# Moving the residual and layer norm behind the first attention between the last half steps of the previous pair's experts

**Profiler page.** How to read it: one execution, slowest core, us unless ns; L and a number is a source line. 1 busy time by engine, 2 the same in 40 slices (tenths; PEclk the granted TensorE clock), 3 DMA queues, 4 the chain that set the end, 5 groups by cost and what they waited for, 6 DMA issues and landing times.

```text
span 1312.3 us, 17245 instructions
## 1 busy us (share of the span) xinstructions
PE 1045.0 (80%) x6500; PEld 619.3 (47%) x6500; DVE 765.8 (58%) x1569; ACT 545.9 (42%) x1060; POOL 228.1 (17%) x248
## 2 busy tenths in 40 slices
PE   3877878866996888885799688777679878788788
PEld 3444646544342564653444356554434336556332
DVE  3646374365765737446585564745467564663566
ACT  3363454433443455433254436433325344634222
POOL 3013041220001305022000321312100041322100
PEclk9598989885997998987699799898779989998889
DMA  9020000001121000000012000000101200000021
GB/s 244 21 34 1 1 0 1 1 0 35 50 54 36 1 1 0 1 1 20 23 50 53 28 1 0 2 0 0 35 24 51 42 8 1 0 1 1 0 83 56
DMA packets 60866, 31.68 MB, mean 24 GB/s; under 512 B 38189, under 2 KB 51184, under 8 KB 60784
## 3 DMA queue, kind: packets, MB, share of 16 engines
q1 hardware_dynamic: 59684, 30.42, 8.6%
q10 hardware_dynamic: 972, 0.16, 0.1%
q0 software_dynamic: 128, 0.01, 0.0%
HBM read 28.02 MB, written 2.36 MB: 23 GB/s over the span
## 4 chain that ended last, share of the span: by engine, by line
PE 62%; DVE 24%; ACT 8%; issue 4%; DMA 1%; ACTq 0%; POOL 0%; DVEq 0%; SPq 0%
PE bank L843 5%; PE bank L1113 4%; PE bank L941 4%; PE bank L1106 4%; PE bank L1117 3%; PE bank L1012 3%; PE bank L901 3%; PE bank L927 3%; PE bank L766 2%; PE bank L972 2%; PE bank L631 2%; PE bank L723 2%; PE bank L942 2%; PE bank L751 2%; DVE mx L1721 2%
## 5 line engine op out<-in xcount | busy, mean ns | idle before, releaser
L573 POOL TENSOR_TENSOR arena<-arena,rot 128x256 f32<-128x256 f32 x64 | 51.0, 797 | 611.7 <-ACT arena L1309 611.7
L843 PE MATMUL bank<-w_qkv,hT 128*128 128x512 f32 x192 | 104.0, 688 | 24.4 <-DVE hT L1618 21.8
L1912 DVE SCALAR_TENSOR_TENSOR arena<-bank,vcol,wb 128x512 f32<-128x512 f32 x64 | 48.1, 751 | 87.2 <-ACT arena L1434 59.8
L1261 ACT ACTIVATE PT<-bank 128x512 f32<-128x512 f32 x128 | 69.5, 595 | 64.6 <-PE bank L751 64.3
L1592 DVE TENSOR_REDUCE mx<-bank 128x2 f32<-128x512 f32 x128 | 81.9, 684 | 13.4 <-PE bank L723 13.3
L1434 ACT ACTIVATE arena<-bank,vhalf 128x512 f32<-128x512 f32 (+1 forms) x68 | 46.7, 687 | 101.7 <-PE bank L1106 101.6
L1113 PE MATMUL bank<-nT,w_u 128*128 128x512 f32 x128 | 75.4, 673 | 4.5 <-DVE arena L1926 4.5
L1721 DVE TENSOR_REDUCE mx<-bank 128x2 f32<-128x384 f32 (+1 forms) x96 | 53.3, 597 | 41.7 <-PE bank L901 41.7
L1309 ACT ACTIVATE arena<-bank 128x512 f32<-128x512 f32 x64 | 37.9, 593 | 94.1 <-PE bank L843 94.0
L843 PEld LDWEIGHTS bank<-w_qkv,hT 128*128 128x128 f32 x192 | 40.8, 222 | 74.8 <-issue 54.8
L1366 ACT ACTIVATE PT<-bank 128x320 f32<-128x320 f32 x128 | 48.8, 433 | 64.9 <-PE bank L927 64.9
(11 more groups left out here) (229 smaller groups left out, 2226.1 us busy)
## 6 DMA issues: line engine op xcount, KB each, us to landing
wb<-w_dram SPq DMA_DIRECT2D x128, 128.0 KB, 2.9
w_qkv<-in_L_ffn_wqkv SPq DMA_DIRECT2D x2, 768.0 KB
x_tok<-in_x SPq DMA_DIRECT2D x4, 256.0 KB, 3.1
c_tok<-in_ctx SPq DMA_DIRECT2D x4, 256.0 KB, 3.8
order_dram<-att SPq DMA_DIRECT2D x16, 64.0 KB, 4.1
x_tok<-order_dram SPq DMA_DIRECT2D x8, 128.0 KB, 2.1
out<-o_out SPq DMA_DIRECT2D x4, 256.0 KB, 2.3
w<-in_L_ffn_w SPq DMA_DIRECT2D x2, 341.0 KB
```

What stands on the lines that cost most here:

```text
L573: nc.gpsimd.tensor_tensor(qk_s[:, m, :, 0:h2], qk[:, m, :, h2:LD], tab[:, :, 0:h2].to_broadcast([128, LH, h2]), ALU.mult)
L843: mm(bank[proj[n % 6]][:, :], hT[:, :, :].rearrange("p b n -> p (b n)")[:, 128 * t:128 * t + 128], w_qkv[:, l, INNER * part:INNER * part + ...
L1261: A(PT[:, n % 4, :, :].rearrange("p a b -> p (a b)"), bank[5 + n % 2][:, :], ACT.Exp, scale=float(DH) ** -0.5).then_inc(s_a_exp, 1)
```

**Starting point.**

| what | value |
| --- | --- |
| time, median of 3 runs | 1314.02 us (1313.04 to 1314.56) |
| time of the profiled execution, and its span | 1314.08 us, 1312.3 us |
| busy: TensorE, VectorE, ScalarE, GpSimd | 80%, 58%, 42%, 17% |
| mean granted TensorE clock | 0.894 of full speed |
| the chain that ended last | PE 62%, DVE 24%, ACT 8%, issue 4%, DMA 1% |
| issue to landing of `x_tok<-order_dram` (8 DMAs of 128 KB) | 2.1 us median |
| 384.00 to 390.00: PE busy, granted clock | 5.50 us, 1.00 |
| 390.00 to 402.00 | 10.53 us, 1.00 |
| 402.00 to 408.40 | 3.46 us, 0.84 |
| 408.40 to 416.40 | 7.95 us, 0.70 |
| 416.40 to 423.60 | 1.40 us, 0.75 |
| 423.60 to 428.00 | 4.37 us, 0.63 |

**Task.**

```python
x = x + tanh(g_xattn[0]) * _L0_xattn_ref(_layernorm(x), ctx_1024, ctx_1024, Wq, Wk, Wv)
x = x + tanh(g_ffn[0])   * _L0_ffn_ref(_layernorm(x), ...)      # two local layers
x = x + tanh(g_xattn[1]) * _L1_xattn_ref(_layernorm(x), ctx_1024, ctx_1024, ...)
x = x + tanh(g_ffn[1])   * _L1_ffn_ref(_layernorm(x), ...)      # experts

def _L0_ffn_ref(x, ...):
    def _layer(x, wqkv, ...):
        h = shift_token(x)
        qkv = h @ wqkv
        ...
```

**Change tried.** In the first attention of a turn, both batches' result, residual, centring, squares and variances are issued between the last half steps of the experts instead of behind them (batch 0) and between the projections (batch 1). The norm's Ln and Exp on ScalarE stand behind the last Tanh and one table load; the normalisation of both batches on VectorE stands ahead of the last half step. The addition of the experts' result (`final`) comes after both norms on VectorE, and its transposes (`final_turned`) stand behind the projection of tile 0 on TensorE. Batch 1 uses bank 6 instead of bank 1. SyncE's program is unchanged. `squared`, `norm_act`, `centre_pe`, `var_pe` and `normal` themselves are unchanged.

```diff
--- before.py
+++ after.py
@@ -782,7 +782,7 @@
 
                     pe.wait_ge((s_order_read0, s_order_read1)[bb], of((s_order_read0, s_order_read1)[bb], 16))
                     for t in range(TPB * bb, TPB * bb + TPB):
-                        last = tr(bank[3 - 2 * bb][:, 128 * t:128 * t + 128], x_tok[:, t, :], ident)
+                        last = tr(bank[3 + 3 * bb][:, 128 * t:128 * t + 128], x_tok[:, t, :], ident)
                     last.then_inc(s_a_result_turned, 1)
 
                 def attention(before):
@@ -825,17 +825,26 @@
                         if s == 10:
                             back_A(0)
                     back_A(1)
+                    experts(27)
+                    result_A(0)
+                    experts(29)
+                    centre_pe(xT, 0, 3, s_stream, NB + 1)
+                    experts(30)
+                    var_pe(1, 0, 3)
+                    experts(31)
+                    result_A(1)
+                    experts(33)
+                    centre_pe(xT, 1, 6, s_stream, NB + 2)
+                    experts(34)
+                    var_pe(1, 1, 6)
                     experts(STEPS)
-                    result_A(0)
-                    centre_pe(xT, 0, 3, s_stream, NB + 1)
-                    var_pe(1, 0, 3)
-                    if before:
-                        before["final_turned"]()
-
-                def project(l, t):
+
+                def project(l, t, before=None):
                     pe.wait_ge(s_shifted, of(s_shifted, 2 * NB * l + t // TPB + 1))
                     for part in range(3):
                         n = 3 * t + part
+                        if n == 5 and before:
+                            before["final_copied"]()
                         if n >= 6:
                             pe.wait_ge(s_l_projection_out, of(s_l_projection_out, l * 3 * T + n - 5))
                             if part < 2:
@@ -863,14 +872,11 @@
                     pe.wait_ge(s_local_weights, 16 * len(local_loads))
                     for l in range(LAYERS):
                         for t in range(0 if l == 0 else 1, T - 1):
-                            if l == 0 and t == 1 and before:
-                                before["final_copied"]()
-                            if l == 0 and t == TPB:
-
-                                result_A(1)
-                                centre_pe(xT, 1, 1, s_stream, NB + 2)
-                                var_pe(1, 1, 1)
-                            project(l, t)
+                            if l == 0 and t == 1:
+                                pe.wait_ge(s_normal, of(s_normal, NB + 2))
+                                if before:
+                                    before["final_turned"]()
+                            project(l, t, before if l == 0 else None)
 
                         def turned(m):
 
@@ -1277,14 +1283,15 @@
                     experts(9 + PAIRS_A)
                     act.wait_ge(s_a_values, of(s_a_values, PAIRS_A))
                     A(osum[:, T - 1, :], bank[7][:, 0:256], ACT.Copy).then_inc(s_a_sums_out, 1)
-                    experts(STEPS)
+                    experts(29)
+                    squared(1, 0, 3)
+                    experts(33)
                     log_exp()
-                    squared(1, 0, 3)
                     norm_act(1, 0, 3)
-                    if before:
-                        before["final_stored"]()
-
-                def local():
+                    squared(1, 1, 6)
+                    norm_act(1, 1, 6)
+
+                def local(before):
 
                     for l in range(LAYERS):
                         def inverse(t):
@@ -1341,12 +1348,10 @@
                         projected(0)
                         if l:
                             log_exp()
+                        elif before:
+                            before["final_stored"]()
                         projected(1)
-                        if l == 0:
-                            squared(1, 1, 1)
                         inverse(0)
-                        if l == 0:
-                            norm_act(1, 1, 1)
                         projected(2)
                         inverse(1)
                         for bb in range(NB):
@@ -1461,7 +1466,7 @@
                 before = turns[i - 1] if i else None
                 turns[i]["front"](before)
                 turns[i]["attention"](before)
-                turns[i]["local"]()
+                turns[i]["local"](before)
                 turns[i]["linear"](turns[i + 1] if i + 1 < TURNS else None)
             last = turns[TURNS - 1]
             last["fill"](2)
@@ -1620,11 +1625,11 @@
                 def stream_A(bb):
 
                     dve.wait_ge(s_a_result_turned, of(s_a_result_turned, bb + 1))
-                    V.scalar_tensor_tensor(out=xT[:, cols(bb)], in0=bank[3 - 2 * bb][:, cols(bb)], scalar=tg[:, 0:1],
+                    V.scalar_tensor_tensor(out=xT[:, cols(bb)], in0=bank[3 + 3 * bb][:, cols(bb)], scalar=tg[:, 0:1],
                                            in1=xT[:, cols(bb)], op0=ALU.mult, op1=ALU.add).then_inc(s_stream, 1)
 
                 def normal_A(bb):
-                    normal(1, bb, 3 - 2 * bb, fT)
+                    normal(1, bb, 3 + 3 * bb, fT)
                     dve.wait_ge(s_normal, of(s_normal, NB + bb + 1))
                     shifted(bb)
 
@@ -1662,11 +1667,16 @@
                         if s == 10:
                             quotient_A(0)
                     quotient_A(1)
+                    experts(29)
+                    stream_A(0)
+                    experts(32)
+                    stream_A(1)
+                    experts(34)
+                    normal_A(0)
+                    normal_A(1)
                     experts(STEPS)
                     if before:
                         before["final"]()
-                    stream_A(0)
-                    normal_A(0)
 
                 def layer_added(l, b):
 
@@ -1741,14 +1751,9 @@
                             layer_added(l - 1, 1)
                         rotated(1)
                         rotated(2)
-                        if l == 0:
-
-                            stream_A(1)
                         scaled(0, l)
                         scaled(1, l)
                         rotated(3)
-                        if l == 0:
-                            normal_A(1)
                         scaled(2, l)
                         scaled(3, l)
 
```

**Effect.** Change in run time: +0.47%.

The changed kernel takes 1321.08 us (median of 5 runs, 1318.69 to 1321.29) beside 1314.07 us (1313.04 to 1315.45) for the kernel before on the same chip: a ratio of 1.0047, 95% interval 1.0034 to 1.0061. It is 0.5% slower; the forecast was 1303 us and faster. The profiled span is 1318.9 us beside 1312.3 us.

The account below looks back on a forecast made before the run. The prediction took one serial chain at a time, over TensorE's products and projections, the norms and VectorE's scaling, as the bound. Gains of 3 x 3 + 3 = 12 us, less a little for later stages, gave 1303 us, range 1295 to 1314.

Parts of the forecast that it names:

- The wait: 5.9 us a turn: Turns 1 to 3, TensorE at batch 0's transposes: a new 5.9 us stall until the read lands at 395.8.
- Another 4.0 us between the half steps, so that the first projection comes 4.6 us later: Centrings, variances and waits for VectorE and ScalarE add 4.0 us; the first projection starts at 413.0 instead of 408.44.
- The low clock takes back 2.6 us at worst: Behind the stall TensorE drops to 1.2 GHz; three products at double time take back 2.6 us at worst.
- From the first projection to the end of tile 1's scaling, 13.3 us instead of 22.7 us: With norm 1 already done, VectorE's rotations and scalings need about 13.3 us, not 22.7; scaling ends 4.9 us earlier.
- Turns 1 to 3 gain 3 us each: Scaling ends 4.9 us earlier; with the low clock's cost, a gain of 3 us was taken in each turn.
- Later stages absorb "a little": From the 12 us sum, a little is taken off for what later stages absorb, giving 1303 us.
- Turn 0 gains 3 to 4 us: No experts; projections wait for batch 1's read, start near 92.7; scaling ends near 105.6 instead of 109.75, gaining 3 to 4 us.
- The strongest way to slower: Low clock over all remaining half steps, products at double time; turns 1 to 3 lose 3 us each: 1320 us; slower 0.15.

**Why the prediction was wrong.**

**The cause of the measured time.** The change put the transposes of batch 0's result, in TensorE's program, four half steps ahead of the landing of their data, and the products behind them came only after them. In turns 1 to 3 TensorE stands idle for 5.9, 5.8 and 5.7 us before these transposes, and goes on at 1.2 GHz. With the same interleaving but the transposes taken from a tile that was ready (which leaves out the reordering of the heads), so that there is no wait, the kernel took 1290.28 us; with the real data and the transposes four half steps later it took 1289.77 us. The changed kernel took 1321.08 us. So the order of a few lines on one engine is the whole difference between 0.5% slower and 1.8% faster.

The forecast had this wait, at its right length. It was wrong in what it set against the wait and behind it. Counted at the last scaling of tile 1, it gave turns 0 to 3 together 12 us, and took about 1 us off for later stages. The traces show 5.0 us there, 7.0 us short. The stretch from there to the last maximum of batch 0 then takes 9.7 us, 8.7 us more than allowed, and 1.9 us are lost elsewhere. Together these are the 17.6 us between the gain of 11 us that was forecast and the loss of 6.6 us between the spans.

Step by step:

- *The wait: 5.9 us a turn.* Right: 5.88 us in turn 1. It was read from the issue time of the read and its 2.1 us to landing, since nothing in the change brought the read forward.
- *Another 4.0 us between the half steps, so that the first projection comes 4.6 us later.* This term failed. The half steps that take 13.2 us alone (389.91 to 403.11 in the kernel before) took 20.4 us behind the wait with the norm pieces between them, an addition of 7.2 us. The first projection came 7.9 us later, counted from the last value products (29.5 us behind them instead of 21.6 us). Where the clock stayed full, in turn 1 with the wait filled by spare products and in turns 2 and 3 without the wait, the stretch took 16.1 us. So the pieces themselves add 2.9 us, less than the 4.0 us, and 4.3 us were the low clock.
- *The low clock takes back 2.6 us at worst.* This is the same miss, named. It was priced as three products at double time, and the gain was taken as 3 us instead of 4.9 us for it. But the half steps form one chain over three engines: while VectorE and ScalarE work through theirs TensorE is idle again (2.01 us), the clock falls again (0.78 in 402 to 408, with single matmuls 0.85 us apart instead of 0.43 us in it), and the following pieces come late too. Without the wait turn 1 still had that second fall, and its stretch took 17.8 us; there the wait's own low clock is 2.6 us, the size that was forecast. In turns 2 and 3 it is 3.9 and 4.4 us, as without the wait the clock didn't fall there at all. Filling the wait gave about 10 us over the kernel by the medians.
- *From the first projection to the end of tile 1's scaling, 13.3 us instead of 22.7 us.* Nearly right: 417.15 to 431.07 is 13.9 us. With both norms behind the last half step and nothing interleaved, the scaling came 8 us earlier per turn and the kernel took 1298.41 us.
- *Turns 1 to 3 gain 3 us each.* At the last scaling only 0.9, 1.4 and 1.0 us of it were there. In turn 1, 3.3 us had gone ahead of the first projection.
- *Later stages absorb "a little".* This term was mis-sized most: about 1 us was allowed for it, and it took 9.7 us over the four turns (3.0, 1.8, 3.1 and 1.8 us), more than all that was left. In the kernel before, TensorE was busy with tile 2's projections for 4.37 of the 4.40 us from 423.6 to 428, while VectorE waited, and the clock was full when the score products for the maxima came. Now those projections are done early, TensorE has 1.33 us of work in 426 to 430 while VectorE rotates and scales, and the clock falls to 0.50 from 430 to 436, over these score products. Sixteen of them take 2.08 us instead of 1.16 us. By the last maximum of batch 0 the turns had lost 1.35, 0.90, 1.65 and 0.80 us.
- *Turn 0 gains 3 to 4 us.* Wrong: 1.7 us at the last scaling, and a loss of 1.35 us at the last maximum. That all projections wait for batch 1's read was forecast, and so was its landing. But from the transposes of batch 1 to the first projection it took 4.0 us, where 2.8 us had been allowed (granted clock 0.50 in 89 to 93), and from there to the end of the scaling 14.3 us instead of 12.9 us.
- *The strongest way to slower* was the low clock over all the remaining half steps, with 1320 us and a chance of 0.15. The mechanism is in part what happened: the clock was 0.50 in 396.7 to 402, 0.78 in 402 to 408, 0.91 in 408 to 413 and full from there. But that its 1320 us lies near the measured 1321 us is luck: it came from a loss of 3 us in each of turns 1 to 3 and a gain in turn 0, and the traces show smaller losses in turns 1 to 3, a loss in turn 0 too, and most of what was given back behind the scaling, where this rival had nothing. The 5.9 us wait that was forecast should have given the case more weight, since the trace before showed the clock at 0.84 and then 0.70 behind stretches with less idle time in one piece.

The Trainium skill, page "TensorE: Matmul & The Clock Gate", section "HAM oscillation — how this bites in real kernels", describes a kernel whose TensorE waits for a DMA in every round and so starts each round's products cold, at the half clock. By that rule the half clock is to be charged behind every wait of this kind. The trace agrees: 0.50 granted for 5.3 us behind the 5.88 us wait, and 1.00 in the run with the wait filled.

What stays open: 1.9 us of the 6.6 us between the two spans lie outside the changed stretch. That the same instructions meet the low clock there for shorter or longer is likely, but wasn't shown to be the reason. One such stretch, early in turn 1 and with the same code in both kernels, had a granted clock of 0.80 before (324.0 to 341.5) and 0.62 after (323.6 to 341.5). Whether it would be so in each run wasn't tried. No run held the clock up at the score products for the maxima either: the 9.7 us there are read from the traces. In turn 1 the rows account for them: 1.8 us are lost, and the products and transposes at the half clock take 1.8 us longer.

**What to carry to other kernels.**

Before work is moved ahead in the program of an engine that takes its instructions in order, look up when its data lands: the issue time of the DMA plus its time to landing, against the time at which the engine will reach the instruction. If the data lands later, everything behind the instruction waits, so place it behind as many independent pieces as cover the gap. Here moving the two waits by four and by two half steps was worth 31 us (1321.08 to 1289.77 us). Price an idle stretch of TensorE as its length and the slow products behind it (2.6 to 4.4 us behind 5.7 to 5.9 us here), and look for the next place where TensorE will run dry once the old one is gone.

**What the runs showed of the hardware beyond what was expected.**

- TensorE work that nobody needs can pay: 26 bf16 products (5.78 us) in front of a wait kept the granted clock at 1.00 for the products behind it, and made the kernel about 10 us faster by the medians (1310.72 us beside 1321.08 us), with a wider scatter between runs (7 us beside under 3 us). It still ran 21 us behind the kernel that only waited later (1289.77 us).
- A piece of work that comes earlier can lower the clock of a later one. In turn 1 of the changed kernel and of all four runs made from it the first score products for the maxima took 2.08 us instead of 1.16 us, at a granted 0.50 instead of 1.00; in the changed kernel the stretch from the last scaling to the last maximum gave back 1.8 to 3.1 us a turn.
